# A decoder layer on one core: rounds woven into half-slots with the next batch's projections, 64-row score halves and a folded query weight

### What does this kernel compute?

```python
def attn(x, W_qkv, W_out):                     # x: (8, 256, 256)
    q, k, v = split_heads(x @ W_qkv)           # 16 heads of 16 columns
    s = q @ k.T / sqrt(16) + window_mask       # key j of row i: i-64 < j <= i
    return merge_heads(softmax(s) @ v) @ W_out

def xattn(x, ctx, Wq, bq, Wk, bk, Wv, bv):     # ctx: (8, 77, 192)
    q, k, v = x @ Wq + bq, ctx @ Wk + bk, ctx @ Wv + bv
    return softmax(q @ k.T / sqrt(256)) @ v

def ffn(x, expert_sel, keys, values):          # 32 experts of size 128, 4 taken per row
    gate = top_4(sigmoid(x @ expert_sel.T))
    return sum_e(gate[e] * relu(x @ keys[e]) @ values[e])

x = layernorm(x + attn(x))
x = layernorm(x + xattn(x, ctx))
out = layernorm(x + ffn(x))
```

### What does the change do?

Scores: a pair of groups is now split by rows and not by halves of the columns. Group r of a pair takes partitions 64r to 64r+63 of `qx` and `kt`, and the score matmuls alternate between the two halves, each half into its own PSUM bank; their number is as before. Cross-attention: q k^T = x (Wq k^T) + bq k^T, so Wq is multiplied into the context keys once in round 0 (`k2w`, with `k2b` for the bias), and a round's query projection with its eviction is replaced by one more matmul per tile, of ones with `k2b`. Round 0 makes 13 pieces of context where it made 8. Order: the projections of batch b+1 and its first pair of scores stand in round b between the groups of b; the round is a list of eight half-slots on each engine, and the job banks are assigned by hand. The normalised rows of the second normalisation go into `x2` first, and are copied four times into `xs` later. The diff, without the declarations, the parts for the first round and ScalarE's order:

```diff
+    HK = P // 2
+    BANK_AT = [0, 1, 2, 0, 1, 2, 0, 2]
+    SINCE = [2, 5, 3, 3, 3, 3, 3, 2]
+    PIECES = 13
...
+        x2 = sb("x2", [P, TB, D])
...
+        k2w = ctx_room[:, 0:DC * B * LK].rearrange("p (c k) -> p c k", c=DC)
+        k2b = ctx_t
+        ones_f = ctx2_room[:, 0:P]
+        wq_t = spare_t
...
+                elif i == 2 * DC:
+                    pe.wait_ge(weights_in, 16 * (2 + PAIRS))
+                    for k in range(DC):
+                        for c in range(DC):
+                            last = pe.transpose(bank[:, k * D + c * P:k * D + c * P + P], wq_sb[:, c, k * P:k * P + P], ident[:])
...
+                    c, h = (i - PIECES + 2 * DC) // 2, (i - PIECES + 2 * DC) % 2
                     o = bank[:, 0:HB * LK]
                     f = slice(h * HB * LK, (h + 1) * HB * LK)
-                    pe.matmul(o, wk_sb[:, c * P:c * P + P], ctx_t[:, f], start=True, stop=False)
-                    last = pe.matmul(o, wk2_sb[:, c * P:c * P + P], ctx2_t[:, f], start=False, stop=True)
+                    for k in range(DC):
+                        last = pe.matmul(o, wq_t[:, k, c * P:c * P + P], k2t[:, k, f], start=(k == 0), stop=(k == DC - 1))
...
-            def score(b, g):
-                qb, c = g // DC, g % DC
+            def score(b, qb):
                 k0, kw = keys_of(qb)
+                g = 2 * qb
                 n = b * NG + g
-                o = bank_s[g % SG]
-                w(pe, sub_done, n - before(g) + 1)
-                pe.matmul(o[:, 0:GP * kw], ident_bf[:], (mask0 if qb == 0 else mask)[:].rearrange("p a j -> p (a j)"),
-                          start=True, stop=False, skip_group_check=True)
-                for a in range(GP):
-                    if g == 0:
-                        pe.wait_ge(qx_in[a], b * 32 + 32)
-                    last = pe.matmul(o[:, a * kw:a * kw + kw], qx[:, c * NQ + qb, 2 * a:2 * a + 2, :].rearrange("p h q -> p (h q)"),
-                                     kt[:, c, k0:k0 + kw], start=False, stop=True, skip_group_check=True)
-                last.then_inc(s_ready, 1)
+                if qb == 0:
+                    pe.wait_ge(freed["k"], b + 1)
+                w(pe, sub_done, n + max(0 - SINCE[g], 1 - SINCE[g + 1]) + 1)
+                banks = [bank_s[BANK_AT[g]], bank_s[BANK_AT[g + 1]]]
+                for o in banks:
+                    pe.matmul(o[:, 0:GP * kw], ident_bf[:], (mask0 if qb == 0 else mask)[:].rearrange("p a j -> p (a j)"),
+                              start=True, stop=False, skip_group_check=True)
+                for c in range(DC):
+                    for i in range(2):
+                        for r in range(2):
+                            a = 2 * r + i
+                            if qb == 0 and c == 0:
+                                pe.wait_ge(qx_in[a], b * 32 + 32)
+                            f, at = slice(HK * r, HK * r + HK), (c * 2 + i) * kw
...
+            def tail_cs(t1):
+                bank_free(pe, "cs", t1 + 1)
+                pe.wait_ge(freed["x1t"], t1 + 1)
+                pe.wait_ge(k2b_step, 3)
+                o = job_bank["cs"]
+                for t in range(TB):
+                    pe.matmul(o[:, t * LK:t * LK + LK], ones_f, k2b[:, bass.ds(t1 * LK, LK)], start=True, stop=False)
+                    for k in range(DC):
+                        last = pe.matmul(o[:, t * LK:t * LK + LK], x1t[:, k, t * P:t * P + P],
+                                         k2w[:, k, bass.ds(t1 * LK, LK)], start=False, stop=(k == DC - 1))
+                last.then_inc(done["cs"], 1)
...
+            def round_(b, att, front, tail, late):
                 t1, t2 = b - 1, b - 2
                 first = isinstance(b, int) and b == 0
+                if att:
+                    score(b, 1)
+                    turn_probs(b, 0)
                 if front:
+                    front_xt(b + 1)
+                if tail:
+                    attend(t1, 7)
+                if att:
+                    turn_probs(b, 1)
                 if front:
+                    front_q(b + 1)
+                if att:
+                    attend(b, 0)
+                if tail:
+                    tail_at(t1)
+                if att:
+                    score(b, 2)
+                    turn_probs(b, 2)
+                    attend(b, 1)
...
+                if tail:
+                    tail_op(t1)
+                if late:
+                    late_x2t(t2)
+                if att:
+                    turn_probs(b, 3)
+                if front:
+                    front_k(b + 1)
+                if att:
+                    attend(b, 2)
...
+                if late:
+                    late_lg(t2)
+                if att:
+                    score(b, 3)
+                    turn_probs(b, 4)
+                    attend(b, 3)
...
+                if tail:
+                    tail_x1t(t1)
+                if att:
+                    turn_probs(b, 5)
+                    attend(b, 4)
...
+                if tail:
+                    tail_cs(t1)
+                if late:
+                    late_rk(t2)
+                if front:
+                    score(b + 1, 0)
+                if att:
+                    turn_probs(b, 6)
+                    attend(b, 5)
...
+                if tail:
+                    tail_p2t(t1)
+                if att:
+                    turn_probs(b, 7)
                 if front:
...
+                    front_v(b + 1)
+                if att:
+                    attend(b, 6)
+                if tail:
+                    tail_co(t1)
...
+            front_xt(0)
+            pe.wait_ge(wqkv_in[0], 16)
+            front_q(0)
+            pe.wait_ge(wqkv_in[1], 16)
+            front_k(0)
+            pe.wait_ge(wqkv_in[2], 16)
+            front_v(0)
+            turn_context()
+            pe.wait_ge(consts, 1)
+            score(0, 0)
+            round_(0, True, True, False, False)
+            round_(1, True, True, True, False)
+            round_(2, True, True, True, True)
+            with pe.Fori(3, B - 1) as b:
+                round_(b, True, True, True, True)
+            round_(B - 1, True, False, True, True)
+            round_(B, False, False, True, True)
+            round_(B + 1, False, False, False, True)
...
-                    if g == 4:
-                        act.wait_ge(done["cq"], t1 + 1)
-                        for c in range(DC):
-                            ins = act.activation(q2t[:, c, :], job_bank["cq"][:, c * S:c * S + S], ACT.Identity,
-                                                 bias=bq_sb[:, c:c + 1])
-                        ins.then_inc(freed["cq"], 1)
...
-                if not isinstance(t2, int) or t2 < B - 1:
-
-                    w(dve, scattered, t2 * (16 * TB * TOPK))
-                    w(dve, done["x2t"], t2)
+                w(dve, done["x2t"], t2)
                 for t in range(TB):
-                    dve.tensor_scalar(xs_of(t2)[:, t, :, 0:D], r2[:, t, :].unsqueeze(1).broadcast_to([P, TOPK, D]),
-                                      mv2[:, t, 0:1], lnv2[:, 5, t:t + 1], ALU.subtract, ALU.mult).then_inc(x2_done, 1)
+                    dve.tensor_scalar(x2[:, t, :], r2[:, t, :], mv2[:, t, 0:1], lnv2[:, 5, t:t + 1],
+                                      ALU.subtract, ALU.mult).then_inc(x2_done, 1)
+            def copies(t2):
+                dve.wait_ge(x2_done, t2 * TB + TB)
+                for t in range(TB):
+                    dve.tensor_copy(xs_of(t2)[:, t, :, 0:D], x2[:, t, :].unsqueeze(1).broadcast_to([P, TOPK, D])).then_inc(xs_done, 1)
 
...
+            def round_(b, att, front, tail, late):
                 t1, t2 = b - 1, b - 2
                 first = isinstance(b, int) and b == 0
+                if tail:
+                    normalise(t1, 6)
+                if late:
+                    cross_residual(t2)
+                if att:
+                    soft_max(b, 2)
+                if tail:
+                    normalise(t1, 7)
+                if att:
+                    keep_v(b)
+                    soft_max(b, 3)
                 if late:
                     layer_norm2(t2)
+                if att:
+                    normalise(b, 0)
+                    soft_max(b, 4)
...
+                if att:
+                    normalise(b, 1)
+                if tail:
+                    out_residual(t1)
+                if att:
+                    soft_max(b, 5)
...
+                if tail:
+                    layer_norm1(t1)
+                if att:
+                    normalise(b, 2)
+                    soft_max(b, 6)
                 if front:
+                    keep_k(b + 1)
...
+                if late:
+                    top_experts(t2)
+                if att:
+                    normalise(b, 3)
+                    soft_max(b, 7)
...
+                if late:
+                    copies(t2)
+                if tail:
+                    cross_max(t1)
+                if att:
```

(210 more changed lines are left out.)

330 lines of the change are left out of this document (138 added, 192 removed).

### What did one profiled run look like?

One profiled execution on the slowest core, in us unless ns is written; L12 is line 12 of the kernel. 1 busy time (PEld: TensorE's weight loads), 2 busy tenths in 40 slices (PEclk: granted clock), 3 DMA queues, 4 the chain that ended last, 5 costly groups with the idle time before them and its releaser, 6 DMA issues.

```text
span 526.3 us, 10074 instructions
## 1 busy us (share of the span) xinstructions
PE 419.6 (80%) x2821; PEld 365.3 (69%) x2845; DVE 347.9 (66%) x978; ACT 193.6 (37%) x484; POOL 164.8 (31%) x190
## 2 busy tenths in 40 slices
PE   6999999999999999999999767208998999893000
PEld 5567899897998988988989745208987877773000
DVE  3356376886886877868858744524877777773196
ACT  1022254353441543534415412113655555550025
POOL 6000000005023041050140311451777777777100
PEclk9699999999999999999999966557999999998555
DMA  6520240414513425135034100125556565550694
GB/s 161 143 81 2 50 141 26 128 40 121 151 28 110 133 72 136 62 118 153 10 101 140 47 34 15 67 83 159 165 184 194 174 194 177 183 174 0 226 411 160
DMA packets 60928, 62.59 MB, mean 119 GB/s; under 512 B 16521, under 2 KB 54758, under 8 KB 60907
## 3 DMA queue, kind: packets, MB, share of 16 engines
q1 hardware_dynamic: 53227, 45.46, 29.4%
q0 software_dynamic: 7680, 16.87, 9.0%
HBM read 35.94 MB, written 27.36 MB: 120 GB/s over the span
## 4 chain that ended last, share of the span: by engine, by line
PE 52%; DVE 15%; issue 15%; POOL 9%; DMA 4%; ACT 2%; SPq 1%; POOLq 1%; DVEq 0%; ACTq 0%
PE bank_s L588 9%; PE bank_o L613 9%; PE bank_m L564 8%; POOL parts L505 7%; PE bank_m L573 6%; PE bank_t L598 4%; POOL rows L494 3%; DVE pb L966 2%; DVE mx L963 2%; PE bank_m L782 2%; PE bank_m L556 2%; PE bank_s L762 2%; PE bank_m L686 1%; PE bank_t L773 1%; DMA keys_sb<-parts 1%
## 5 line engine op out<-in xcount | busy, mean ns | idle before, releaser
L494 POOL DMA_INDIRECT rows<-xs,slot x56 | 54.4, 972 | 271.0 <-DVE slot L1119 256.0
L613 PEld LDWEIGHTS bank_o<-vw,pt 128*128 128x128 f32 (+1 forms) x512 | 63.7, 193 | 10.5 <-issue 10.2
L588 PEld LDWEIGHTS bank_s<-kt,qx 128*128 128x128 f32 x512 | 67.5, 196 | 4.3 <-DMA qx<-qt 1.0
L613 PE MATMUL bank_o<-vw,pt 128*128 128x33 f32 (+1 forms) x512 | 66.2, 273 | 4.9 <-DVE att L983 4.9
L588 PE MATMUL bank_s<-kt,qx 128*128 128x128 f32 (+1 forms) x512 | 68.0, 277 | 2.6 <-DMA qx<-qt 0.8
L801 ACT ACTIVATE pb<-pb 128x512 f32<-128x512 f32 (+1 forms) x64 | 36.9, 577 | 52.1 <-DVE pb L966 51.9
L505 POOL DMA_INDIRECT parts<-qx,xs x48 | 47.3, 986 | 14.6 <-issue 14.0
L809 ACT ACTIVATE pt<-bank_t 128x512 f32<-128x512 f32 (+1 forms) x64 | 37.9, 592 | 30.9 <-PE bank_t L598 30.4
L963 DVE TENSOR_REDUCE mx<-bank_s 128x4 f32<-128x512 f32 (+1 forms) x64 | 39.6, 619 | 11.7 <-PE bank_s L588 10.8
L966 DVE TENSOR_TENSOR pb<-bank_s,mx 128x512 f32<-128x512 f32 (+1 forms) x64 | 40.0, 625 | 3.7
L598 PE MATMUL bank_t<-ident,pb 128*128 128x128 f32 (+1 forms) x256 | 38.4, 273 | 0.3 <-ACT pb L801 0.2
(11 more groups left out here) (200 smaller groups left out, 783.1 us busy)
## 6 DMA issues: line engine op xcount, KB each, us to landing
xs<-rows SPq DMA_DIRECT2D x48, 129.0 KB
rows<-pad_rows SPq DMA_DIRECT2D x8, 516.0 KB, 7.3
keys_sb<-in_L_ffn_keys SPq DMA_DIRECT2D x16, 256.0 KB, 4.1
values_sb<-in_L_ffn_values SPq DMA_DIRECT2D x8, 512.0 KB, 6.4
keys_sb<-parts SPq DMA_DIRECT2D x8, 512.0 KB, 7.4
values_sb<-parts SPq DMA_DIRECT2D x8, 512.0 KB, 13.1
xg<-rows SPq DMA_DIRECT2D x24, 129.0 KB
wqkv_sb<-rows SPq DMA_DIRECT2D x24, 129.0 KB
```

The lines of the kernel that those rows point to most:

```text
L494: pool.indirect_dma_start(rows_dram, bass.IndirectOffsetOnAxis(ap=slot_of(b)[:, n:n + 1], axis=0), xs_of(b)[:, t, k, :], None).then_inc(sc ...
L588: last = pe.matmul(o[:, a * kw:a * kw + kw], qx[:, c * NQ + qb, 2 * a:2 * a + 2, :].rearrange("p h q -> p (h q)"), kt[:, c, k0:k0 + kw], s ...
L613: last = pe.matmul(bank_o[:, a * VC:a * VC + VC], pt[g % 2][0:kw, a * P:a * P + P], vw[0:kw, window, c * GP + a, :], start=True, stop=True)
```

### How fast was the old version?

| | before |
|---|---|
| time, median of 3 | 529.32 us |
| profiled execution: its time, its span | 528.1 us, 526.3 us |
| TensorE matmuls (PE) busy, share of the span | 419.6 us, 80% |
| weight loads (PEld) | 365.3 us, 69% |
| VectorE (DVE) | 347.9 us, 66% |
| ScalarE (ACT) | 193.6 us, 37% |
| GpSimd (POOL) | 164.8 us, 31% |
| the chain that ended last | PE 52%, DVE 15%, issue 15%, POOL 9%, DMA 4% |

### What was predicted before the run?

TensorE was taken to bind a steady round, and after the change TensorE and VectorE each other at 32.3 us. 529.3 - 21 (seven rounds) - 4 (last rounds) + 3 (round 0) = 507 us, range 492 to 523.

### What happened to the run time?

The edit cost 5.9% of the run time.

| | before | after |
|---|---|---|
| time, median of 10 runs | 529.58 us | 561.99 us (556.65 to 567.09) |
| ratio after/before, 95% interval | | 1.0591 (1.0541 to 1.0641) |
| profiled execution: its time, its span | 528.1, 526.3 us | 558.7, 556.9 us |
| PE, DVE, ACT busy in the span | 419.6, 347.9, 193.6 us | 432.2, 353.2, 186.1 us |
| granted clock, mean over the span | 0.896 | 0.819 |

The kernel became 6% slower, where 507 us were forecast. The ratio is taken over the fast executions alone, so it is not quite that of the two medians. The stretches of the kernel after, with the columns of the earlier trace rows: a steady round (from one transpose of the attention's output to the next), two stretches inside it, and the last rounds.

The account below looks back on a forecast made before the run.

Parts of the forecast that it names:

- a round of 32.3 us, 3.0 less in each of seven: Steady rounds: TensorE about 30 us, VectorE 28.1 busy, binding each other; 32.3 us a round, 21 us less over seven.
- the handing of the output bank to and fro: Steady round: one output bank passes between TensorE and VectorE, so 32.3 us was taken for the round.
- The price at full clock: Steady round: TensorE's work was priced from a round with matmuls busy 34.03 of 35.30 us at full clock.
- The way to the other side: Halves not side by side, TensorE waits 0.3 us eight times: round 36.5 us, kernel about 535 us; slower 0.11.
- The 64-row score halves: Score matmuls of a round, 6.3 + 2.0 us: side by side, up to about 4 us falls away, 3 counted.
- The folded query weight: Cross query projection: 2.0 us off a steady round against about 0.5 of ones matmuls; last rounds about 4 us less.
- The first round: Round 0 makes five more pieces of context, counted as 3 us more.
- the forecast's sum: Whole kernel: 529.3 - 21 - 4 + 3 = 507 us.

### Why was the prediction wrong?

The forecast was 507 us, 4% faster; the kernel took 561.99 us, 6% slower.

**The main cause.** In the woven round VectorE's list has the normalisation of attention group 3 behind the choice of experts of an older batch. The group's product was done at 202.1 us; VectorE came to it at 206.08 us. Only one PSUM bank takes these products, so TensorE stood idle for 4.03 us, and behind that its granted clock was 0.50 for 14.16 us. That round took 40.88 us where one had taken 35.30; the five full rounds had waits of 3.78 to 4.04 us and together took 200.42 us where they had taken 176.63. Two runs show it from either side. With the normalisation moved ahead of the choice of experts and the copies of the normalised rows moved back, nothing else, the kernel took 529.03 us (0.9987 of before). With the list as changed but 16 useless matmuls in the wait it took 527.39 us (1.0015 of before), though TensorE had more to do and went on as late. So most of it was the clock: 40.88 - 33.72 = 7.2 us in that round, and 6.5 on average over the five. The wait by itself cost little: a round with the wait gone and the clock held took 33.15 us, 0.6 less.

The Trainium skill, page "TensorE: Matmul & The Clock Gate", section "Architectural detail: the array is 16× 32×32, not 1× 128×128", states that ScalarE and VectorE are strict first in, first out. The trace agrees: the ready normalisation stood 4 us behind work whose result TensorE took only at 211.39 us.

**The step that failed: a round of 32.3 us, 3.0 less in each of seven.** The five full rounds took 39.25 to 40.88 us instead, and the two lighter stretches beside them came out 1.7 longer and 3.1 shorter. The 32.3 us were a sum of each engine's busy time plus a guess for the handing of the output bank to and fro. As a sum it was near: with the wait gone and the clock held, rounds took 33.15 us, with TensorE busy for 30.65 us and VectorE for 27.49 in one without filling, where 30 and 28.1 were counted. What the sum could not show is where in VectorE's list each item stands against the item that TensorE needs next. That could have been read from the diff and the trace before: between group 3's product and its normalisation the change put a block of 3.5 us, and TensorE had only a transpose of 4 instructions and the transpose of x1 to do meanwhile. In the kernel before the same block stood behind the normalisation, and the cross query projection ran beside it (1.97 us), which the change removed.

**The price at full clock.** All TensorE durations were taken from a round whose clock was 1.00, as if the round after would keep it. The mean clock over the span went from 0.896 to 0.819. Even with the long wait gone the clock fell in three of five rounds, which took 35.2 to 36.3 us instead of 33.15; filling three short waits with seven matmuls brought all to 33.2 us and the kernel to 521.14 us (0.9863 of before).

**The way to the other side.** The prediction's case for a slower kernel was TensorE waiting for VectorE, 0.3 us in each of eight half-slots, with no gain from the halves, and 535 us. The direction was right, but not by that mechanism: one long wait with the clock behind it was far dearer than the 2.4 us of short waits that it counted, and the halves did gain.

**What held.** The 64-row score halves run side by side: 8.3 us a round became 4.8 at the full clock, 3.5 less, where 3 were counted. Put back to full rows, the changed kernel took 578.67 us, 17 us more, with nearly the same wait (4.2 us), so the halves are no cause of the loss. The Trainium skill, page "TensorE: Matmul & The Clock Gate", section "Part 3: Packing small matmuls — row/col tiling", says that matmuls in different row groups run concurrently; the trace agrees, with 16 instructions of a pair in 1.16 us against 1.95 with full rows in the same order. The folded query weight left the list of a round, and the stretch from the last output transpose to the first expert tile became 2.9 us shorter, where 4 were counted; no run isolated this.

**The first round.** 3 us were counted for its five more pieces of context. They took 7.3 us of TensorE's time, a part of it at a fallen clock, and 5.3 in the fastest variant. The first output transpose came 12.3 us later, or 9.9 in the fastest variant; nearly 7 us of TensorE's time up to there is work of the next batches done early. This was read from the traces only, and no run isolated it. Against the forecast's sum the fastest variant, with the short waits filled, lost about 7 us up to there (9.9 for 3) and about 8 us from the first to the eighth of these transposes, which became 13.1 us shorter and not 21. So these runs reached 521 and not 507 us.

**What stays open.** Why the clock fell behind waits of about half a microsecond in some rounds and not in others: nearly the same three waits (0.64, 0.48, 0.46 and 0.64, 0.49, 0.47 us) stood in two rounds of one execution, and it fell in one. The kernel before has a wait of 0.78 us in a steady round and keeps 1.00. What sets a round of 33.15 us, with neither TensorE nor VectorE busy throughout, was not isolated either.

### What carries over to other kernels?

When work of several batches is woven into one list per engine, a sum of busy times is not enough: for each buffer that is handed back and forth, count what stands in the releasing engine's list between "ready" and "released", and compare it with what the waiting engine has left to do. A long block that nobody waits for yet goes behind the short release, not in front of it. And an idle TensorE is priced with what its clock does afterwards: here 4 us of idling brought about 7 us more of slow matmuls.

### What did the runs show of the hardware that was not expected?

After 4.03 us of idling the granted clock was 0.50 for 14.16 us although TensorE was busy for 14.15 of them; sixteen matmuls whose result nobody reads, 3.61 us in the same place, kept it at 1.00. So useless work made the kernel 34.6 us faster. A pair of 64-row score groups at full clock took 1.16 us for 16 instructions where full rows took 1.95 us in the same order, with the same number of instructions and weight loads.
